# Adjacency rows in 128-row blocks as the stationary operand of a GNN-and-experts kernel

### Which function is being tuned?

```python
x = x + gnn(layernorm(x), adj, weight, bias)          # weight: 256 x 128
x = x + ffn(layernorm(x))

def gnn(x, adj, weight, bias):
    a = adj.astype(x.dtype)
    deg = jnp.sum(a, axis=1, keepdims=True)
    x1 = a @ x / deg
    return jnp.concatenate([x1, x], axis=1) @ weight + bias

def ffn(x, ...):
    logits = jnp.mean(x, axis=0) @ Wr + br            # one route for all 4096 tokens
    ...                                               # softmax, capacity, top 2 of 8 experts
    h = gelu(x @ W1[e] + b1[e]); y = h @ W2[e] + b2[e]
    return layer_norm(sum(w_e * y_e) + x, gamma, beta)
```

### Which lines change?

A step is now a block of 128 rows (2 MB), in 32 steps without loops, with four raw buffers. SyncE alone issues the adjacency: four transfers of 512 KB per block, each to all 128 partitions in runs of 1 KB. `y_parts` holds, per 128 rows of `x`, LN(x)*W for the neighbour half of the weight (in high and low float16 parts, scaled) and one column of that scale: 257 columns, which move past the transposed adjacency as the stationary operand. So a block's result is rows x (high, low, row sum). The weight's products are made before the stream is used, from raw `x` and a weight whose column means are taken off; ScalarE casts half a block of the first four blocks between the groups of that prologue. Casts are 128x2048 and sum nothing.

```diff
-        adj_raw = [sb(f"adj_raw{s}", [P, Q, 2, QS], I32) for s in range(2)]
-        adj_pair = sb("adj_pair", [P, Q, QS, 2], F16)
-        adj_t = [sb(f"adj_t{s}", [P, Q, L, 2 * L], F16) for s in range(2)]
-        xs_parts = sb("xs_parts", [P, T, 2, D], F16)
+        adj_raw = [sb(f"adj_raw{s}", [P, Q, G * S], I32) for s in range(RAWS)]
+        adj_16 = [sb(f"adj_16_{s}", [P, Q, G * S], F16) for s in range(2)]
+        adj_t = [sb(f"adj_t{s}", [P, T // 2, P, 2], F16) for s in range(4)]
+        y_parts = sb("y_parts", [P, T, DW], F16)
...
-        x_q = x.rearrange("(q b a) f -> q a b f", q=Q, b=T, a=L)
-        adj_v = adj.rearrange("(k n c e) (q s) -> n k q c e s", k=Q, n=NB, c=L, e=2, q=Q)
+        x_q = x.rearrange("(q h b a e) f -> h q a b (e f)", q=Q, h=2, a=L, e=2)
+        adj_v = adj.rearrange("(m b v g e) (u s) -> b e m u (v g) s", m=Q, g=G, v=V, e=2, u=U)
...
+            for i in range(T):
+                s = i % RAWS
+                for m in range(Q):
+                    if i >= RAWS:
+                        sp.wait_ge(cast_done, 2 * (i - RAWS) + m // 2 + 1)
+                    sp.dma_start(adj_raw[s][:, m, :], adj_v[i // 2, i % 2, m]).then_inc(raw_in[s][m], 16)
...
+            def cast(i, h):
+                s = i % RAWS
+                for m in range(2 * h, 2 * h + 2):
+                    act.wait_ge(raw_in[s][m], 16 * (i // RAWS + 1))
+                if i >= 2:
+                    act.wait_ge(turned, 4 * (i - 2) + 2 * h + 2)
+                act.activation(adj_16[i % 2][:, 2 * h:2 * h + 2, :], adj_raw[s][:, 2 * h:2 * h + 2, :], ACT.Copy)\
+                   .then_inc(cast_done, 1)
...
+            for g in range(1, NF + 1):
+                if g < NF:
+                    copy_xt(g)
+                high_y(g - 1)
+                cast((g - 1) // 2, (g - 1) % 2)
+            for i in range(TC, T):
+                for h in range(2):
+                    cast(i, h)
...
+            def turn(i, m):
+                dve.wait_ge(cast_done, 2 * i + m // 2 + 1)
+                if i >= 4:
+                    dve.wait_ge(agg_done, i - 3)
+                dve.transpose(
+                    adj_t[i % 4][:, :, m * L:m * L + L, :].rearrange("p b r e -> p b (r e)").bitcast(U32)
+                    .rearrange("p (w b) (v g) -> p g b w v", w=4, v=V),
+                    adj_16[i % 2][:, m, :].bitcast(U32)).then_inc(turned, 1)
...
+            def own_and_low_y(g):
+                dve.wait_ge(rstd1_done, g + 1)
+                for t in range(TC * g, TC * g + TC):
+                    dve.wait_ge(y_hi_done, t // 2 * 2 + 2)
+                    dve.scalar_tensor_tensor(y_parts[:, t, D:2 * D], p_lin(t, 0), rstd1[:, t:t + 1],
+                                             y_parts[:, t, 0:D], ALU.mult, ALU.subtract).then_inc(y_lo_done, 1)
+                    dve.scalar_tensor_tensor(x_res[:, t, :], p_lin(t, 1), rstd1[:, t:t + 1], x_res[:, t, :],
+                                             ALU.mult, ALU.add).then_inc(self_added, 1)
+
+            for g in range(NF):
+                own_and_low_y(g)
+                for m in range(2):
+                    turn(g // 2, 2 * (g % 2) + m)
...
+            def aggregate(i):
+                pe.wait_ge(turned, 4 * i + 4)
+                if i >= 4:
+                    pe.wait_ge(x2_done, i - 3)
+                for t in range(T):
+                    mm = pe.matmul(p_agg[i % 4], adj_t[i % 4][:, t // 2, :, t % 2], y_parts[:, t, :],
+                                   start=(t == 0), stop=(t == T - 1))
+                mm.then_inc(agg_done, 1)
...
+            pe.wait_ge(y_lo_done, T)
+            pe.wait_ge(self_added, T)
+            pe.wait_ge(scale_spread, 1)
+            for i in range(T):
+                aggregate(i)
...
```

More of the change, by code:

```diff
@@ L88, in gnn_moe_kernel @@
         bn6b = sb("bn6b", [P, 2, 6])
[L89 to L96, removed]
+        mv2 = sb("mv2", [P, T, 2])
+        var2 = sb("var2", [P, 1])
+        rstd2 = sb("rstd2", [P, T])
+        rdeg = sb("rdeg", [P, 2])
+        scale_16 = sb("scale_16", [P, 1], F16)
+        scale_32 = sb("scale_32", [P, 2])
         (LOGITS, NEG_MAX_1, EXP_1, SUM_1, INV_SUM, WEIGHTS_1, WR_MEAN, INV_LOAD, SCALED, NEG_MAX_2, EXP_2, SUM_2,
@@ L198, in gnn_moe_kernel, with load_x @@
         block = ctx.enter_context(nc.Block())
[L200 to L210, removed]
+        def load_x(queue, h, q):
+            queue.dma_start(x_res[L * q:L * q + L, h * T // 2:(h + 1) * T // 2, :], x_q[h, q]).then_inc(x_in[h], 16)
@@ L228, in _ @@
[L228 to L233, removed]
+            for h in range(2):
+                for q in range(2):
+                    load_x(sp, h, q)
+            for i in range(T):
[4 more added lines that the diff above has]
+                    sp.dma_start(adj_raw[s][:, m, :], adj_v[i // 2, i % 2, m]).then_inc(raw_in[s][m], 16)
@@ L263, in _ @@
[L263 to L280, removed]
@@ L324, in _ @@
-            for g in range(PEEL):
-                step(g, g % 2)
-            with act.Fori(PEEL, NB - 4, 2) as g0:
-                for j in range(2):
-                    step(g0 + j, (PEEL + j) % 2)
-            for g in range(NB - 3, NB):
-                step(g, g % 2)
-            copies(NB, NB % 2)
-            for b in range(NB - 4, NB):
-                keep_high(b, b % 2)
+            act.dma_start(wg[:, :, :], gnn_weight.rearrange("(h f) o -> f h o", h=2)).then_inc(wg_in, 16)
+            for h in range(2):
+                for q in range(2, Q):
+                    load_x(act, h, q)
@@ new lines, in _ @@
+            copy_xt(0)
+            for g in range(1, NF + 1):
[4 more added lines that the diff above has]
+            for i in range(TC, T):
+                for h in range(2):
+                    cast(i, h)
+                if i >= 9 and i % TC == 1:
+                    keep_high(i // TC - 2)
+            keep_high(NF - 2)
+            act.wait_ge(xnt_done, T)
+            act.activation(xn_hi[:, (NF - 1) * FW:NF * FW], p_turn[(NF - 1) % 2][:, :], ACT.Copy).then_inc(xnt_copied, 1)
@@ L444, in _ @@
-            pool.wait_ge(weights_in, 16 * 7)
-            pool.wait_ge(eps_set, 1)
-            for g in range(4):
-                pool.wait_ge(norm1_done, 8 * (g + 1))
-                pool.tensor_tensor(x_res[:, 8 * g:8 * g + 8, :], x_res[:, 8 * g:8 * g + 8, :],
-                                   bg_all[:, :].unsqueeze(1).broadcast_to([P, 8, D]), ALU.add).then_inc(bias_added, 1)
-            pool.wait_ge(low_done, 4)
-            for g in range(PEEL):
-                step(g, g % 2)
-            with pool.Fori(PEEL, NB - 2, 2) as g0:
-                for j in range(2):
-                    step(g0 + j, (PEEL + j) % 2)
@@ new lines, in first_deviations @@
+            def first_deviations(g):
+                r = rstd1[:, TC * g:TC * g + TC]
+                pool.wait_ge(stats1_done, TC * g + TC)
+                pool.tensor_scalar(r, mv1[:, TC * g:TC * g + TC, 1], EPS, None, ALU.add).then_inc(pool_step, 1)
+                pool.wait_ge(pool_step, 2 + g)
+                pool.tensor_tensor(r, r, neg_half[:, 0:TC], ALU.pow).then_inc(rstd1_done, 1)
+            for g in range(2):
+                first_deviations(g)
+            pool.wait_ge(scale_done, 1)
@@ new lines, in _ @@
+            pool.tensor_copy(y_parts[:, :, 2 * D:DW], scale_16[:, :].unsqueeze(1).broadcast_to([P, T, 1]))\
+                .then_inc(scale_spread, 1)
+            for g in range(2, NF):
+                first_deviations(g)
+            pool.wait_ge(weights_in, 16 * 6)
+            for g in range(NF):
+                pool.wait_ge(self_added, TC * g + TC)
+                pool.tensor_tensor(x_res[:, TC * g:TC * g + TC, :], x_res[:, TC * g:TC * g + TC, :],
+                                   bg_all[:, :].unsqueeze(1).broadcast_to([P, TC, D]), ALU.add).then_inc(bias_added, 1)
@@ new lines, in inverse_deviation, with add_beta @@
+            def inverse_deviation(i):
+                pool.wait_ge(stats2_done, i + 1)
+                if i >= 1:
+                    pool.wait_ge(rstd2_done, i)
+                pool.tensor_tensor(var2[:, :], mv2[:, i, 1:2], eps_const[:, 0:1], ALU.add).then_inc(var2_done, 1)
+                pool.wait_ge(var2_done, i + 1)
+                pool.tensor_tensor(rstd2[:, i:i + 1], var2[:, :], neg_half[:, 0:1], ALU.pow).then_inc(rstd2_done, 1)
+            def add_beta(i):
+                pool.wait_ge(norm2_done, i + 1)
+                pool.tensor_tensor(x_res[:, i, :], x_res[:, i, :], beta_all[:, :], ALU.add).then_inc(beta_added, 1)
@@ L478, in _ @@
             pool.wait_ge(sel_done, 1)
[L479 to L491 removed]
+            skips(0)
@@ L493, in _ @@
+            skips(1)
+            for f in range(NF):
+                for h in range(2):
+                    rstds(2 * f + h, h)
+                if f + 2 < NF:
+                    pool.wait_ge(ysum_done, 2 * f + 2)
+                    skips(f + 2)
         @block.vector
         def _(dve):
[L496 to L502 removed]
@@ L527, in self_term @@
```

(209 more changed lines are left out.)

509 lines of the change are left out of this document (114 added, 395 removed).

### Where does the old version spend its time?

How to read it: one execution, slowest core, us unless ns; L and a number is a source line. 1 busy time by engine, 2 the same in 40 slices (tenths; PEclk the granted TensorE clock), 3 DMA queues, 4 the chain that set the end, 5 groups by cost and what they waited for, 6 DMA issues and landing times.

```text
span 329.1 us, 6620 instructions
## 1 busy us (share of the span) xinstructions
PE 221.5 (67%) x1955; PEld 193.0 (59%) x1955; DVE 189.8 (58%) x516; ACT 212.9 (65%) x364; POOL 95.4 (29%) x169
## 2 busy tenths in 40 slices
PE   0000003896796795966969669699689579999990
PEld 0000002784794684846748467488689459999980
DVE  0069993545647645465464564546546764776774
ACT  0012188988899886988878898789886245444410
POOL 7038780000212212121221212212122504454442
PEclk9999999997997979879788797899959979999997
DMA  9999929999999999999999999999999000111111
GB/s 199 244 303 320 237 76 242 276 281 284 281 287 288 291 298 300 305 307 304 305 305 304 306 306 304 304 306 310 312 292 295 22 2 1 36 46 40 41 47 50
DMA packets 30837, 74.55 MB, mean 227 GB/s; under 512 B 4480, under 2 KB 13712, under 8 KB 30816
## 3 DMA queue, kind: packets, MB, share of 16 engines
q1 hardware_dynamic: 18256, 39.33, 42.5%
q10 hardware_dynamic: 12320, 34.61, 37.2%
q0 software_dynamic: 240, 0.34, 0.5%
HBM read 72.17 MB, written 2.10 MB: 226 GB/s over the span
## 4 chain that ended last, share of the span: by engine, by line
DMA 47%; PE 15%; DVE 11%; issue 9%; ACT 9%; ACTq 5%; SPq 1%; DVEq 1%; POOL 0%; POOLq 0%
DMA adj_raw<-in_adj_dram 42%; PE bank L906 8%; ACT adj_pair L269 8%; DMA x_res<-in_x_dram 5%; ACTq L257 5%; DVE xs L506 4%; PE bank L893 2%; PE bank L895 2%; PE bank L894 2%; DVE bn L499 2%; SPq L223 1%; DVE mv L502 1%; DVE xs L565 1%; DVE adj_t L523 0%; DVE x_res L546 0%
## 5 line engine op out<-in xcount | busy, mean ns | idle before, releaser
L269 ACT ACTIVATE adj_pair<-adj_raw 128x1024 f16<-128x1024 int32 x128 | 166.4, 1336 | 16.3 <-issue 12.0
L760 PE MATMUL bank<-adj_t,xs_parts 128*128 128x256 f16 (+2 forms) x1280 | 137.7, 274 | 46.4 <-DVE adj_t L523 46.4
L760 PEld LDWEIGHTS bank<-adj_t,xs_parts 128*128 128x128 f16 x1280 | 113.0, 107 | 67.9 <-DVE adj_t L523 36.7
L523 DVE STREAM_TRANSPOSE adj_t<-adj_pair 128x1024 uint32<-128x1024 uint32 (+1 forms) x65 | 79.7, 1228 | 82.5 <-ACT adj_pair L269 82.5
L421 POOL TENSOR_TENSOR deg_spread<-lane_mask,deg_part 128x128 f32<-128x128 f32 x32 | 12.2, 403 | 109.7 <-ACT adj_pair L269 109.7
L358 ACT ACTIVATE adj_t<-bank,b_sel 128x512 f32<-128x512 f32 x32 | 21.3, 688 | 24.8 <-PE bank L895 24.7
L906 PEld LDWEIGHTS bank<-adj_pair,adj_t 128*128 128x128 f32 x256 | 30.6, 192 | 1.1
L906 PE MATMUL bank<-adj_pair,adj_t 128*128 128x128 f32 x256 | 30.7, 275 | 0.0
L772 PE MATMUL bank<-ident,xs_parts 128*128 128x128 f16 x64 | 6.6, 228 | 29.1 <-DVE xs_parts L512 29.1
L772 PEld LDWEIGHTS bank<-ident,xs_parts 128*128 128x128 f16 (+1 forms) x64 | 5.3, 122 | 29.2 <-DVE xs_parts L512 29.2
L269 ACT ACTIVATION_READ_ACCUMULATOR adj_pair<-adj_raw 128x1 f32 x128 | 22.4, 175 | 0.0
(11 more groups left out here) (108 smaller groups left out, 270.2 us busy)
## 6 DMA issues: line engine op xcount, KB each, us to landing
adj_raw<-in_adj_dram SPq DMA_DIRECT2D x128, 256.0 KB, 21.9
adj_raw<-in_adj_dram ACTq DMA_DIRECT2D x128, 256.0 KB, 21.0
out_dram<-adj_raw SPq DMA_DIRECT2D x32, 64.0 KB
x_res<-in_x_dram SPq DMA_DIRECT2D x2, 512.0 KB, 9.3
x_res<-in_x_dram ACTq DMA_DIRECT2D x2, 512.0 KB, 12.3
adj_raw<-in_L_ffn_W_dram SPq DMA_DIRECT2D x1, 1024.0 KB, 14.0
adj_raw<-in_L_ffn_b_dram SPq DMA_DIRECT2D x1, 512.0 KB, 13.3
wg<-in_L_gnn_weight_dram POOLq DMA_DIRECT2D x1, 128.0 KB, 8.1
```

Of the source, the lines that this page charges most:

```text
L269: act.activation(adj_pair[:, k, :, e], adj_raw[s][:, k, e, :], ACT.Copy, accum_out=deg_part[s][:, k, e:e + 1]).then_inc(cast_done, 1)
L523: dve.transpose(adj_t[s][:, k, tiles, :].rearrange("p b r -> p (b r)").bitcast(U32), adj_pair[:, k, columns, :].rearrange("p s e -> p (s e ...
L760: mm = pe.matmul(p_agg[s][:, 2 * L * k0:2 * L * k1].rearrange("p (k r) -> p k r", k=k1 - k0), xs_parts[:, b, part, :], adj_t[s][:, k0:k1, ...
```

### What were the times without the change?

| | |
|---|---|
| median of 3 runs | 334.93 us (332.32 to 335.31) |
| profiled execution | 330.9 us, its span 329.1 us, mean TensorE clock 0.926 of full |
| busy: TensorE / VectorE / ScalarE / GpSimd | 67% / 58% / 65% / 29% of the span |
| DMA | 74.55 MB in 30,837 packets, 227 GB/s over the span |
| chain of work that ended last | DMA 47%, TensorE 15%, VectorE 11%, ScalarE 9% |

### What happened to the run time?

The kernel now needs 6.0% more time.

The changed kernel took 359.17 us (353.11 to 377.14, 4 runs) against 333.62 us (331.22 to 335.31): slower, with a ratio of 1.060 (95% interval 1.046 to 1.073). The ratio compares the executions within 1.5% of each kernel's fastest; two of this kernel's four lie 3% and 7% above it. The profiled execution took 353.5 us, its span 351.7 us.

A forecast was written before the change was run, and what follows sets the result against it. The adjacency stream was taken as the bound: 69.2 MB at 335 GB/s land at 209 us, then 80 us plus 2 make a 291 us span, and 4 more give 295 us, range 274 to 332 (8 chances in 10).

The forecast's parts named there:

- What bounds the stage: In the rewritten stage, the adjacency stream sets the pace with full DMA engines; 2 MB take 6.7 to 7.6 us.
- The hole closes: At slice 5, full buffers waiting for LN cost most of 8.2 us; casts between prologue groups were to remove this.
- Expect an even spread to be worth more than small packets cost: In the adjacency stream, writing all 128 partitions at once was to outweigh 1 KB packets, giving 335 GB/s.
- the sum: Whole kernel: 69.2 MB at 335 GB/s land at 209 us; the tail gives 291 us span, then 295 us time.
- two queues meeting at the same partitions: In the kernel before, this was the reading of a rate wandering from 276 to 312 GB/s with full engines.
- The remaining terms: Behind the landing 80 us plus 2; casts about 2.1 us each; ScalarE and VectorE some 5 us a block; 4 us span-to-median.
- The way to end slower: In the stream, packet cost limits engines near 255 GB/s; last block at 273 us, about 358 us; slower overall had 0.19.

### Why was the prediction wrong?

**The main cause.** The change reads the adjacency in transfers of 512 KB whose source is cut, by its outermost loop, in 16 pieces that each fill eight neighbouring partitions. Such transfers flowed at 235 to 299 GB/s in all five kernels that have them, where the kernel before, with 32 partitions a transfer and two queues, moved 276 to 312. So the last block landed at 273.4 us in place of 248.2, and that is the loss. With runs of 512 bytes, which bring the cut to 32 pieces of four partitions, the kernel took 326.0 us, 27 us less than the changed kernel's fastest execution, although its packets are half as long. With near runs of 4 KB, where little but the cut differs, 32 pieces took 259.6 us and 16 pieces 360.7. These are the kernels with transfers to all 128 partitions; the rates are those of the slices of the span in which the stream runs, without its first and last ones:

| runs | cut | read | GB/s | us, median | us, fastest |
|---|---|---|---|---|---|
| 4 KB | 32 pieces of 4 partitions | near | 396 to 414 | 259.6 | 259.0 |
| 1 KB | 32 pieces of 4 | near | 344 to 350 | 289.5 | 287.7 |
| 512 B | 32 pieces of 4 | slices, 32 KB pitch | 277 to 296 | 326.0 | 324.8 |
| 1 KB (the changed kernel) | 16 pieces of 8 | slices, 32 KB pitch | 241 to 299 | 359.2 | 353.1 |
| 1 KB, two queues | 16 pieces of 8 | slices, 32 KB pitch | 242 to 284 | 364.0 | 354.2 |
| 1 KB | 16 pieces of 8 | slices, 33 KB pitch | 239 to 275 | 371.4 | 361.2 |
| 4 KB | 16 pieces of 8 | slices, 64 KB pitch | 235 to 277 | 344.2 | 331.0 |
| 4 KB | 16 pieces of 8 | near | 243 to 278 | 360.7 | 334.5 |

The second column sorts the list. With it at 16, run length, order, pitch and number of queues change the rate little; with it at 32 the rate is steady and falls with the run length. The rates of the last two rows come from executions of 362 us; in their fastest ones the stream must have averaged some 275 GB/s (an estimate: 331.0 and 334.5 us less the 80 us behind the last landing). Even so the fastest execution with 4 KB runs and 16 pieces, 331.0 us, is 27% above the 259.6 us of the same runs in 32 pieces.

Nor do the DMA engines stand idle in the slow cut. These stretches are from the two kernels with near runs of 4 KB, cut in 32 pieces and in 16 (busy time of PE, PEld, DVE, ACT, POOL; clock, DMA share, GB/s):

```profile
100.00:140.00 40.00, 36.67 (x315) 30.32 (x313) 37.60 (x107) 32.92 (x22) 11.54 (x30) 1.00 1.03 408
```
```profile
100.00:140.00 40.00, 25.64 (x155) 18.91 (x156) 20.12 (x54) 19.11 (x14) 5.82 (x15) 0.79 1.03 249
```

At the same DMA share a 4 KB packet took about 165 ns of an engine in the first and 270 ns in the second (estimates: 4096 bytes x 16 engines x 1.03, over the rate).

The kernels cut in 32 repeat within about 1% (259.0 to 259.9, 287.7 to 290.7, 324.8 to 326.4 us), those cut in 16 scatter by 4 to 9% (353 to 377, 331 to 362, 334.5 to 362.5 us). But steady times do not make a stream a good one: the kernel with runs of 4 KB to 32 partitions, the slowest of all, repeats within 1.4% (384.4 to 389.9 us).

The number of pieces and the partitions of each were not varied apart, and no other cut was run. That the engines meet at the same ports of the on-chip memory is argued, not shown: no trace says which partitions an engine wrote. The Trainium skill bears on it.
**What bounds the stage: right.** The prediction held that the adjacency stream sets the pace. After the change ScalarE still waited 79.8 us of 200 for it, with the DMA engines full.

**The hole closes: right, and little of the whole.** The prediction expected the pause before the first casts (a slice at 76 GB/s) to go. It went: the engines are full from the first slice on. At most a slice of 8.2 us was won there, and lost again to the rate.

**"Expect an even spread to be worth more than small packets cost": the step that failed.** It took "all 128 partitions at once" for an even spread, and put the stream at 335 GB/s, 207 us for its 69.2 MB. The last block landed at 273.4 us where 209 were expected, 255 GB/s on average. All 128 partitions at once were not enough: what decided was how a transfer is cut, and the change chose 16 pieces of eight. Where the cut is 32 pieces of four, runs of 1 KB reach 348 GB/s and the kernel takes 289.5 us: the sum, with its 335 GB/s and 295 us, describes that kernel and not this one.

The premise of the step was wrong too. It read the wandering 276 to 312 GB/s of the kernel before as two queues meeting at the same partitions. But there SyncE's transfers of the adjacency write partitions 0 to 63 and ScalarE's 64 to 127, so the two never write the same ones. And one queue alone, with runs of 4 KB to 32 partitions, moved 227 to 243 GB/s, less than the two; with near addresses it drifted from 228 up to 365. What holds transfers to 32 partitions down, and why two queues did better, stays open.

**The remaining terms: right.** Behind the last landing 80 + 2 us were expected and 78.3 measured. The casts were put at 2.1 us each and took 1.91 us. Per block, ScalarE and VectorE were put at some 5 us; from 60 to 260 us they were busy 98.3 and 131.0 us, which is 3.9 and 5.2 us for each of some 25 blocks (an estimate from the 264 GB/s of that stretch), below the 8 us that the stream took for one. This holds although the transposes are dear: they write with a step of 16 bytes and took 1049 ns, where the same 128x512 elements written side by side took 683 ns (below). The 4 us added between span and median time were 7.5 here (351.7 and 359.2 us).

**The way to end slower: the right time, by luck.** It put 255 GB/s, the last block at 273 us and 358 us in all; measured were 255 GB/s on average, 273.4 us and 359.2 us. But it blamed the cost of small packets, and the kernel with packets half as long took 326.0 us, because its 32 slices feed four partitions each. That the numbers meet is a coincidence.

The transposes of the kernel with near runs of 4 KB in 32 pieces, 60 to 160 us, for the comparison above; those of the changed kernel, with 1049 ns, stand in the section on the result:

```profile
L422 DVE STREAM_TRANSPOSE adj_t<-adj 128x512 uint32<-128x512 uint32 x91 | 58.8, 683 | 4.7 <-ACT adj L241 4.2 <-PE bank L642 0.6
```

### What carries over to other kernels?

Full DMA engines say that the stream is the limit, not that it runs at its best: compare the rate with that of another shape of the same transfer before pricing run lengths. Look at how the outermost loop of a transfer's source cuts the 128 partitions; here 32 pieces of four were clean and 16 pieces of eight were not. With the same 4 KB runs the difference was 75 us between the fastest executions and 101 us between the medians. Before pricing two queues that meet, look in the kernel at which partitions each of them writes.

### What did the runs show of the hardware?

Cut in 32 pieces, a packet's time, as an estimate from the rates, follows a straight line: 4 KB at 408 GB/s are 160.6 ns of one of 16 engines, 1 KB at 348 GB/s 47.1 ns, 512 bytes at 290 GB/s 28.2 ns. From the last two, 0.0369 ns go per byte and 9.3 ns per packet, which gives 160.4 ns for 4 KB. The 512-byte runs lay at a pitch of 32 KB and the others near each other, and one line fits all three. So runs of 1 KB cost 15% of the rate against 4 KB (348 to 408).

A single queue kept 16 engines at 396 to 414 GB/s in a kernel with 27,033 packets, and at 290 in one with 141,720. To 128 partitions, a second queue brought nothing (242 to 284 GB/s against 241 to 299).

A VectorE transpose of 128x512 32-bit elements takes 683 ns when it writes side by side and 1049 ns when it writes with a step of 16 bytes; with a step of 32 bytes, in the kernel with runs of 512 bytes, it took 1036 ns. The rate of the stream did not change that: side by side it took 690 ns in the kernel whose stream ran at 227 to 243 GB/s.
